# A Mamba and FP4 feed-forward layer: weights loaded with two adjacent rows per partition, conv in one piece, weights rounded between the first scans

## The chip, the cores and the metric

The kernel runs on the 8 cores of one Trainium2 chip. Each core takes two of the sixteen sequences and has the full weights; the cores don't talk to each other. The metric is the device time of the slowest core in microseconds. The engines are called as in the profile: PE (TensorE), DVE (VectorE), ACT (ScalarE), POOL (GpSimd) and SP (SyncE, which here only issues DMAs).

## What is computed

Layer normalisation of x, then two branches of the normalised xn that are added to x: a Mamba block and a feed-forward network whose inputs and weights are rounded to a 4-bit grid in blocks of 16.

```python
xz = einsum('bld,ed->ble', xn, in_proj_w); x_in, z = split(xz, 2)
x_in = silu(causal_conv(x_in, conv_w, taps=4) + conv_b)
dbc = einsum('bld,ed->ble', x_in, x_proj_w)        # delta_in (256), B (16), C (16)
delta = softplus(einsum('bld,ed->ble', delta_in, dt_proj_w) + dt_proj_b)
h = exp(delta * A) * h + delta * B * x_in          # scan over 256 tokens, 256 channels x 16 states
y = einsum(h, C) + D * x_in
mamba = einsum('ble,de->bld', y * silu(z), out_proj_w)
fp4(v): scale = max|block of 16| / 6; grid(v / scale) * scale
ffn = fp4(silu(fp4(xn) @ fp4(w_gate).T) * (fp4(xn) @ fp4(w_up).T)) @ fp4(w_down).T
out = x + mamba + ffn
```

x is (16, 256, 128), the inner width of Mamba 256, that of the network 352. Everything is float32.

## The kernel before

The program is written by hand for each engine: every engine runs its list in the written order and waits on semaphores, so what stands where in a list decides what waits for what.

*Layout.* A core has 512 tokens. The 256 channels lie in two halves of 128 partitions. The scan runs over 8 steps (n), each one half and four states (j), so 32 scans of 128 x 512. For each scan ACT makes exp(dt * A) in PSUM (`dA_ps`), and dbx = dt * x * B is made by DVE in step 0 (from `b_bank`, B spread over the partitions by a matmul of PE) and by POOL in the steps 1 to 7 (from `b_rows`, B spread by DMAs through DRAM). PE turns the states, ACT copies them (`hT`), PE sums over the states with C.

*Front.* SP issues x, x_proj, in_proj, the conv taps, five loads of the network's weights, the small weights, and A_log; then a store of zeros (`c_dram`) that later gets C on its diagonals. ACT issues dt_proj. DVE normalises x (to `xn`). PE turns dt_proj and in_proj weights (line 764 and 766; it waits for taps and in_proj together, `conv_in`), turns xn, multiplies dt_proj with x_proj into `deltaT` (line 770), and makes the in_proj product of half 1 (`made["x"]`). Half 1 gets its conv on DVE (lines 509 and 514), half 0 gets it on PE: ACT scales the in_proj weights by the taps (line 356), PE turns them, ACT copies them (`convT`), and one product of four matmuls makes the half (line 798). ACT takes silu of both (lines 376 and 379), PE makes the delta product (line 804), ACT softplus (`dt`, line 383), PE the product for B and C (line 807), ACT its copy `bc_rows` (line 386). From `bc_rows` SP stores and spreads B and C, and PE spreads B for step 0 (`b_over_partitions`). DVE makes u = dt * x (line 534) and then dbx and the scans.

*Rounding.* Rounding to the grid takes, for the weights (`W_`, 1,120 columns), for xn (`X_`, 512) and later for the hidden values (`H_`, 1,408): the largest of each block, three small operations on scales (DVE); a product with the reciprocal (`by_rcp`, POOL); the exponent, a lower bound, an addition and a subtraction (DVE and POOL); a product with the scale (`by_scale`, POOL). PE then turns the weights (`turn_gate_up`, `turn_down`), ACT copies them (gateT, upT: line 395), and PE's b matmuls 2 and 3 stand behind `turn_gate_up(1)` in its list. ACT's exponentials for the third and fourth scan stand behind its copy of upT.

Of the kernel before, what the change touches and what calls it, by code (L numbers as in the profile page):

```python
# [50 lines left out]
def mamba_ffn_program(nc, x, in_proj_w, conv_w, conv_b, x_proj_w, dt_proj_w, dt_proj_b, A_log, D,  # L51
# [11 lines left out]
    with ExitStack() as ctx:  # L63
# [79 lines left out]
        conv_in = sem("conv_in")  # L143
        delta_in = sem("delta_in")
# [817 lines left out]
```

## Time and profile before

| | |
|---|---|
| median of 3 runs | 94.81 us (94.35 to 95.6) |
| the profiled execution | 94.14 us |
| its span on the slowest core (core 6) | 92.3 us |
| spans of the eight cores | 90.0 to 92.3 us |
| busy in the span | PE 71.9, DVE 73.3, ACT 59.9, POOL 57.5 us |

The span is the time from the first to the last instruction of a core. The time of an execution is 1.84 us above the longest span. The groups of rows below give a start and a duration in us, counted from the start of the span. An instruction's duration includes what it waits once it has been started, for instance for memory that another engine holds. In brackets stands how long its engine had been idle, and what it waited for.

### The profile page before, as it was taken

To read this page: it belongs to the slowest core of one execution; us is meant where nothing else is said; L and a number is where in the kernel's file an instruction comes from. 1 tells how busy PE (TensorE), PEld (TensorE's weight loads), DVE (VectorE), ACT (ScalarE), POOL (GpSimd) and SP (SyncE) were. 2 spreads that over 40 slices of the span, in tenths; PEclk is the share of its full clock that TensorE was granted. 3 is DMA by queue.
4 is the path that set the end of the run, shared out by engine and by line. 5 is a ranking of instruction groups with operands and counts; after the bars stand their busy time and mean duration, and the time that the engine had idled before them with its cause. 6 is when DMAs were issued, how large, how long until landed. Compare 5 with 4: busy or idle time off the path is not lost.

```text
span 92.3 us, 1503 instructions; the slowest of 8 cores (90.0 to 92.3 us)
## 1 busy us (share of the span) xinstructions
PE 71.9 (78%) x569; PEld 49.1 (53%) x569; DVE 73.3 (79%) x98; ACT 59.9 (65%) x105; POOL 57.5 (62%) x36
## 2 busy tenths in 40 slices
PE   3952999999599998987297089697595897998370
PEld 2220975532234534665285077586493896985260
DVE  0078274997978780499999999999999989999960
ACT  5012552979914999998755757687978999772000
POOL 6600017309799894992970879999589999930000
PEclk9999999999999999999759755799999999999999
DMA  1979910000018799868970000049000000000004
GB/s 36 274 183 248 408 75 0 0 0 0 0 28 232 236 176 344 209 181 277 312 300 32 0 7 0 0 105 346 11 0 0 0 0 0 7 0 0 0 0 114
DMA packets 6258, 9.56 MB, mean 104 GB/s; under 512 B 1510, under 2 KB 4556, under 8 KB 6124
## 3 DMA queue, kind: packets, MB, share of 16 engines
q1 hardware_dynamic: 5980, 9.22, 33.0%
q10 hardware_dynamic: 272, 0.26, 0.9%
q8 instruction: 4, 0.07, 0.3%
q14 instruction: 2, 0.02, 0.1%
HBM read 8.07 MB, written 1.41 MB: 103 GB/s over the span
## 4 chain that ended last, share of the span: by engine, by line
POOL 32%; DMA 17%; PE 14%; issue 13%; DVE 9%; ACT 5%; SPq 5%; POOLq 3%; DVEq 0%
POOL dbx L687 27%; DMA b_rows<-bc_rows_dram 8%; DMA conv_col<-in_L_attn_conv_w 8%; PE misc_ps L754 5%; DVE dbx L570 4%; DVE hs L554 4%; PE dA_ps L770 3%; POOL fp_quotients L235 3%; POOL fp_quotients L225 3%; POOLq L63 3%; PE misc_ps L877 2%; SPq L295 2%; DMA bc_rows_dram<-bc_rows 2%; PE y_ps L748 1%; ACT L380 1%
## 5 line engine op out<-in xcount | busy, mean ns | idle before, releaser
L687 POOL TENSOR_TENSOR dbx<-u,b_rows 128x1024 f32<-128x1024 f32 x14 | 34.9, 2522 | 3.9 <-DMA b_rows<-bc_rows_dram 3.3
L554 DVE TENSOR_TENSOR_SCAN hs<-dA_ps,dbx 128x512 f32<-128x512 f32 x32 | 37.0, 1203 | 0.5 <-ACT dA_ps L330 0.3
L717 PE MATMUL turn_ps<-ident,hs 128*128 128x128 f32 x112 | 18.5, 316 | 9.5 <-DVE hs L554 9.1
L330 ACT ACTIVATE dA_ps<-dt,A_col 128x510 f32<-128x510 f32 x32 | 21.7, 693 | 4.7 <-DVE hs L554 4.6
L717 PEld LDWEIGHTS turn_ps<-ident,hs 128*128 128x128 f32 x112 | 15.6, 200 | 12.4 <-DVE hs L554 10.5
L337 ACT COPY hT<-turn_ps 128x512 f32<-128x512 f32 x28 | 15.3, 588 | 3.5 <-PE turn_ps L717 3.4
L742 PE MATMUL y_ps<-hT,c_diag 128*32 128x128 f32 x224 | 8.9, 311 | 0.0
L225 POOL TENSOR_TENSOR fp_quotients<-fp_values,ffn_scale 128x1120 f32<-128x1120 f32 x1 | 2.1, 2096 | 9.8 <-DVE ffn_scale L223 9.8
L742 PEld LDWEIGHTS y_ps<-hT,c_diag 128*32 128x32 f32 x224 | 7.0, 148 | 1.4 <-issue 0.5
L760 PE MATMUL misc_ps<-ident 128*128 128x512 f32 x4 | 3.8, 1101 | 1.5 <-POOL ident L648 1.5
L463 DVE BATCH_NORM_STATS2 stats<-x_sb 128x6 f32<-128x128 f32 x4 | 0.9, 281 | 4.9 <-DMA x_sb<-in_L_attn_x 4.9
L225 POOL TENSOR_TENSOR fp_quotients<-fp_values,qh_scale 128x1408 f32<-128x1408 f32 x1 | 2.6, 2588 | 3.2 <-DVE qh_scale L223 3.2
L561 DVE TENSOR_TENSOR fp_values<-fp_values,misc_ps 128x352 f32<-128x352 f32 x3 | 1.6, 521 | 3.8 <-PE misc_ps L754 3.6
L570 DVE TENSOR_TENSOR dbx<-hs,b_rows 128x512 f32<-128x512 f32 x4 | 4.1, 1056 | 0.0
L754 PE MATMUL misc_ps<-xnT,inT 128*128 128x512 f32 x6 | 3.7, 704 | 0.0
L229 POOL TENSOR_TENSOR qx<-qx,qx_step 128x512 f32<-128x512 f32 x1 | 2.3, 2277 | 2.3 <-DVE qx_step L228 2.3
L754 PE MATMUL misc_ps<-xnT,convT 128*128 128x512 f32 x8 | 3.6, 592 | 0.0
L235 POOL TENSOR_TENSOR fp_quotients<-fp_quotients,qh_scale 128x1408 f32<-128x1408 f32 x1 | 2.6, 2593 | 1.6 <-DVE fp_quotients L233 1.6
L770 PE MATMUL dA_ps<-dtwT,xp_nat 128*128 128x256 f32 x8 | 3.4, 571 | 0.0
L872 PE MATMUL misc_ps<-downT,hqT 128*128 128x128 f32 (+1 forms) x24 | 3.0, 274 | 0.0
L342 ACT ACTIVATE rstd<-meanvar 128x4 f32<-128x4 f32 x1 | 0.2, 206 | 4.2 <-DVE meanvar L466 4.2
L224 DVE TENSOR_REDUCE ffn_scale<-fp_values 128x70 f32<-128x1120 f32 x1 | 1.3, 1319 | 2.0 <-DMA fp_values<-in_L_ffn_w_down 2.0
(148 smaller groups left out, 130.8 us busy)
## 6 DMA issues: line engine op xcount, KB each, us to landing
b_rows<-bc_rows_dram SPq DMA_DIRECT2D x10, 512.0 KB, 6.8
c_diag_dram<-c_diag SPq DMA_DIRECT2D x1, 1024.0 KB, 6.4
c_diag<-c_diag_dram SPq DMA_DIRECT2D x2, 512.0 KB, 10.0
x_sb<-in_L_attn_x SPq DMA_DIRECT2D x1, 256.0 KB, 4.1
dtw_nat<-in_L_attn_dt_proj_w ACTq DMA_DIRECT2D x1, 256.0 KB, 3.8
xp_nat<-in_L_attn_x_proj_w SPq DMA_DIRECT2D x1, 256.0 KB, 5.1
in_nat<-in_L_attn_in_proj_w SPq DMA_DIRECT2D x1, 256.0 KB, 5.2
out<-x_sb SPq DMA_DIRECT2D x2, 128.0 KB, 1.9
```

Source lines behind the costliest of these rows:

```text
L225: by_rcp = lambda eng, sc, src, q: eng.tensor_tensor(blk(q), blk(src), wide(sc, 2), ALU.mult)
L235: by_scale = lambda eng, sc, q: eng.tensor_tensor(blk(q), blk(q), wide(sc, 1), ALU.mult)
L330: act.activation(cols(dA_ps[j % 2][:, :]), cols(dt[:, half, :]), ACT.Exp, scale=A_col[:, half, s:s + 1]).then_inc(exp_done, 1)
L337: act.copy(hT[:, n % 2, 4 * q:4 * q + 4, :].rearrange("p o d -> p (o d)"), turn_ps[q % 2][:, :]).then_inc(hT_moved, 1)
L554: dve.tensor_tensor_scan(out=hs[n % 3][:, TOK * j:TOK * j + TOK], data0=dA_ps[j % 2][:, :], data1=dbx[n % 3][:, j, :], initial=0.0, op0=AL ...
L570: dve.tensor_tensor(prod[:, j, :], hs[(STEPS - 1) % 3][:, TOK * j:TOK * j + TOK], c_rows[:, j, :], ALU.mult).then_inc(multiplied, 1)
L687: pool.tensor_tensor(dbx[n % 3][:, 2 * p:2 * p + 2, :], u[:, half, :].unsqueeze(1).broadcast_to([P, 2, TOK]), b_rows[:, SG * sg + 2 * p:SG ...
L717: last = pe.transpose(turn_ps[q % 2][:, o * P:o * P + P], cols[:, 4 * q + o, :], ident[:, :])
L742: last = pe.matmul(y, lhsT=by_off(c_diag[:, sg, :])[:, off, :], rhs=hT[:, n % 2, off, :], start=False, stop=(n in (NSG - 1, STEPS - 2) and ...
L754: last = pe.matmul(ps, lhsT=l, rhs=r, start=(k == 0), stop=(k == len(lhs) - 1))
L760: pe.matmul(misc_ps[0][:, :], lhsT=ident[:, :], rhs=ident[:, :].unsqueeze(1).broadcast_to([P, TILES, P]), start=True, stop=True)
L770: return pe.matmul(dA_ps[0][:, DI * kb:DI * kb + DI], lhsT=xp_nat[:, c, kb * P:kb * P + P], rhs=dtwT[:, c, :], start=(c == 0), stop=(c == 1))
```

## The change

What it does:

- x_proj, dt_proj, the taps, the vectors and A_log are loaded so that a partition gets two adjacent rows (channels 2p and 2p + 1 in place of p and p + 128); the halves are now even and odd channels, and where columns are channels PE reads every other one (`halved`). The three vectors go straight to their columns, without a transpose. The first half of in_proj is laid out alike.
- SP's list: taps right behind x, then x_proj and the small weights, then the network's weights; the zero store behind a wait for all of these. in_proj, the vectors and A_log are now issued by ACT. Each load has its own semaphore.
- One more warm-up matmul of 256 columns on PE. Both delta weight products of a half in one go. The small weights are turned between the two delta matmuls (`turn_small`), and ACT copies them behind both silus.
- DVE copies xnT and `bc_rows` in ACT's place, runs the conv without operations between its four, and starts the weights' scales behind it. xn is rounded by DVE alone, with the fused operations `step_up` and `step_off`.
- The weights are rounded by DVE alone too: exponent ahead of the first dbx, `step_up` behind the first scan, both `step_off` behind the second. dbx and scan alternate in step 0 in place of two and two. POOL keeps `by_rcp` and `by_scale`, x first.

The core of the diff:

```diff
 @block.sync
             sp.dma_start(x_sb[:, :, :], x_t).then_inc(x_loaded, 16)
-            sp.dma_start(xp_nat[:, :, :], x_proj_w[0:DI, :].rearrange("(c p) k -> p c k", p=P)).then_inc(delta_in, 16)
-            sp.dma_start(in_nat[:, :, :], in_proj_w.rearrange("(c p) k -> p c k", p=P)).then_inc(conv_in, 16)
-            sp.dma_start(conv_col[:, :, :], conv_w.rearrange("(c p) o k -> p c (o k)", p=P)).then_inc(conv_in, 16)
+            sp.dma_start(conv_col[:, :, :], conv_w.rearrange("(p c) o k -> p c (o k)", c=2)).then_inc(taps_in, 16)
+            sp.dma_start(xp_nat[:, :, :], x_proj_w[0:DI, :].rearrange("(p c) k -> p c k", c=2)).then_inc(xp_in, 16)
+            sp.dma_start(xp_bc_nat[:, :], x_proj_w[DI:DI + 2 * STATES, :]).then_inc(small_in, 16)
+            sp.dma_start(wo_nat[:, :], out_proj_w).then_inc(small_in, 16)
...
+            sp.wait_ge(ffn_in, 16 * 5)
             sp.wait_ge(c_sb_zeroed, 1)
             sp.dma_start(c_dram, c_diag[:, :, :]).then_inc(c_zeroed, 16)
 @block.scalar
+            act.dma_start(in_nat[:, :, :].rearrange("p (g h) k -> p g h k", g=2),
+                          in_proj_w.rearrange("(g p h) k -> p g h k", g=2, h=2)).then_inc(in_in, 16)
+            for i, src in enumerate((conv_b, dt_proj_b, D)):
+                act.dma_start(channel_cols[:, i, :], src.rearrange("(p c) -> p c", c=2)).then_inc(cols_in, 16)
+            act.dma_start(A_col[:, :, :], A_log.rearrange("(p c) s -> p c s", c=2)).then_inc(a_in, 16)
...
             act.activation(x_in[:, 0, :], misc_ps[0][:, :], ACT.Silu, bias=convb_col[:, 0:1]).then_inc(x_done, 1)
+            act.wait_ge(turned_small, 1)
+            act.copy(small_T[:, :], dA_ps[1][:, 0:4 * STATES + DI]).then_inc(moved_small, 1)
             act.preload_act_table_set("softplus")
 @block.gpsimd
+            pool.wait_ge(qx_v, 4)
+            by_rcp(pool, *X_[0:3]).then_inc(qx_p, 1)
             pool.wait_ge(qw_v, 4)
             by_rcp(pool, *W_[0:3]).then_inc(qw_p, 1)
...
+            pool.wait_ge(qx_v, 7)
+            by_scale(pool, X_[0], X_[2]).then_inc(qx_p, 1)
+            pool.wait_ge(qw_v, 7)
+            by_scale(pool, ffn_scale[:, :, 0:3 * P // QBLK], W_gate[0]).then_inc(qw_p, 1)
             pool.wait_ge(qw_v, 8)
 @block.tensor
             pe.wait_ge(moved_deltaT, 1)
             for i, k in enumerate((1, 0)):
+                if i == 1:
+                    turn_small()
                 pe.wait_ge(x_done, i + 1)
```

How the lists read. First DVE, ahead of u. `conv_x` is the conv of half 1, `ffn_scale` and `fp_quotients`, `fp_steps` belong to the weights, `qx_scale`, `qx`, `qx_step` to xn. Before, from the reduction over xn to the end of the conv:

```order
L224 TENSOR_REDUCE qx_scale<-xn 128x32
L224 TENSOR_REDUCE ffn_scale<-fp_values 128x70
L221 TENSOR_SCALAR ffn_scale<-ffn_scale 128x70
L222 RECIPROCAL ffn_scale<-ffn_scale 128x70
L223 TENSOR_SCALAR ffn_scale<-ffn_scale 128x70
L509 TENSOR_SCALAR conv_x<-misc_ps,conv_col 128x512
L221 TENSOR_SCALAR qx_scale<-qx_scale 128x32
L514 SCALAR_TENSOR_TENSOR conv_x<-misc_ps,conv_col,conv_x 128x2x255
L222 RECIPROCAL qx_scale<-qx_scale 128x32
L514 SCALAR_TENSOR_TENSOR conv_x<-misc_ps,conv_col,conv_x 128x2x254
L223 TENSOR_SCALAR qx_scale<-qx_scale 128x32
L514 SCALAR_TENSOR_TENSOR conv_x<-misc_ps,conv_col,conv_x 128x2x253
```

Of the change, from the end of the conv to u:

```order
L508 SCALAR_TENSOR_TENSOR conv_x<-misc_ps,conv_col,conv_x 128x2x253
L232 TENSOR_SCALAR qx_step<-qx 128x512
L230 TENSOR_REDUCE ffn_scale<-fp_values 128x70
L227 TENSOR_SCALAR ffn_scale<-ffn_scale 128x70
L228 RECIPROCAL ffn_scale<-ffn_scale 128x70
L229 TENSOR_SCALAR ffn_scale<-ffn_scale 128x70
L235 SCALAR_TENSOR_TENSOR qx<-qx_step,qx 128x512
L236 SCALAR_TENSOR_TENSOR qx<-qx_step,qx 128x512
L523 MEMSET dA_ps 128x2 x2
L530 TENSOR_TENSOR u<-dt,x_in 128x512
```

The weights' four scale operations stood ahead of the conv, and stand behind it now, with the rounding of xn (L235, L236) behind them and u at the end.

Next DVE from u to the last scan of step 0 (`hs` is what a scan writes). Before:

```order
L534 TENSOR_TENSOR u<-dt,x_in 128x512
L230 TENSOR_TENSOR fp_quotients<-fp_steps,fp_quotients 128x384
L543 TENSOR_TENSOR dbx<-u,y_ps 128x512
L543 TENSOR_TENSOR dbx<-u,misc_ps 128x512
L554 SCALAR_TENSOR_TENSOR hs<-dA_ps,dbx 128x512 x2
L543 TENSOR_TENSOR dbx<-u,turn_ps 128x512 x2
L554 SCALAR_TENSOR_TENSOR hs<-dA_ps,dbx 128x512 x2
```

Of the change:

```order
L530 TENSOR_TENSOR u<-dt,x_in 128x512
L532 TENSOR_SCALAR bc_rows<-y_ps 32x512
L232 TENSOR_SCALAR fp_steps<-fp_quotients 128x1120
L541 TENSOR_TENSOR dbx<-u,y_ps 128x512
L552 SCALAR_TENSOR_TENSOR hs<-dA_ps,dbx 128x512
L235 SCALAR_TENSOR_TENSOR fp_quotients<-fp_steps,fp_quotients 128x1120
L541 TENSOR_TENSOR dbx<-u,misc_ps 128x512
L552 SCALAR_TENSOR_TENSOR hs<-dA_ps,dbx 128x512
L236 SCALAR_TENSOR_TENSOR fp_quotients<-fp_steps,fp_quotients 128x384
L236 SCALAR_TENSOR_TENSOR fp_quotients<-fp_steps,fp_quotients 128x736
L541 TENSOR_TENSOR dbx<-u,turn_ps 128x512
L552 SCALAR_TENSOR_TENSOR hs<-dA_ps,dbx 128x512
```

The addition (L235) and the subtractions (L236) of the weights stand between the scans, ahead of the third dbx.

Last POOL, from its first rounding to the dbx of the later steps. Before:

```order
L225 TENSOR_TENSOR fp_quotients<-fp_values,ffn_scale 128x1120
L225 TENSOR_TENSOR qx<-xn,qx_scale 128x512
L229 TENSOR_TENSOR qx<-qx,qx_step 128x512
L230 TENSOR_TENSOR qx<-qx_step,qx 128x512
L235 TENSOR_TENSOR fp_quotients<-fp_quotients,ffn_scale 128x384
L230 TENSOR_TENSOR fp_quotients<-fp_steps,fp_quotients 128x736
L235 TENSOR_TENSOR fp_quotients<-fp_quotients,ffn_scale 128x384
L235 TENSOR_TENSOR fp_quotients<-fp_quotients,ffn_scale 128x352
L235 TENSOR_TENSOR qx<-qx,qx_scale 128x512
L687 TENSOR_TENSOR dbx<-u,b_rows 128x1024 x6
```

Of the change:

```order
L231 TENSOR_TENSOR qx<-xn,qx_scale 128x512
L231 TENSOR_TENSOR fp_quotients<-fp_values,ffn_scale 128x1120
L238 TENSOR_TENSOR qx<-qx,qx_scale 128x512
L238 TENSOR_TENSOR fp_quotients<-fp_quotients,ffn_scale 128x384 x2
L238 TENSOR_TENSOR fp_quotients<-fp_quotients,ffn_scale 128x352
L686 TENSOR_TENSOR dbx<-u,b_rows 128x1024 x6
```

Four additions and subtractions are gone from POOL; xn comes ahead of the weights in both products.

## Rows read from the trace of the kernel before

**Rows 1.** cores: span in us and mean granted TensorE clock

```profile
core 6: 92.3 us, clock 0.945
...
core 7: 91.2 us, clock 0.922
```

**Rows 2.** chain that ended last, in order of time: start us, us, what

```profile
2.28 7.04 DMA conv_col<-in_L_attn_conv_w
```

**Rows 3.** stretches of core 6: busy us (instructions) by engine, PEclk, DMA share, GB/s

```profile
40.20:92.30 52.10, 37.51 (x470) 31.80 (x468) 48.46 (x50) 34.33 (x60) 34.22 (x14) 0.90 0.22 73
```

**Rows 4.** timeline of core 6, ACT: start us, us, engine, line, operation, [idle before]

```profile
20.01 0.69 ACT L379 ACTIVATE x_in<-misc_ps,small_T 128x512 f32<-128x512 f32 x1 [0.51 <-PE misc_ps L754]
...
22.01 0.69 ACT L383 ACTIVATE dt<-y_ps,small_T 128x512 f32<-128x512 f32 x1
...
24.01 0.57 ACT L386 COPY bc_rows<-y_ps 32x512 f32<-32x512 f32 x1
...
29.41 0.45 ACT L395 COPY upT<-turn_ps 128x352 f32<-128x352 f32 x1
```

**Rows 5.** timeline of core 6, DVE

```profile
8.40 0.69 DVE L224 TENSOR_REDUCE qx_scale<-xn 128x32 f32<-128x512 f32 x1
...
11.05 1.32 DVE L224 TENSOR_REDUCE ffn_scale<-fp_values 128x70 f32<-128x1120 f32 x1 [1.96 <-DMA fp_values<-in_L_ffn_w_down]
...
13.26 0.20 DVE L223 TENSOR_SCALAR ffn_scale<-ffn_scale 128x70 f32<-128x70 f32 x1
...
17.45 0.74 DVE L514 SCALAR_TENSOR_TENSOR conv_x<-misc_ps,conv_col,conv_x 128x506 f32<-128x506 f32 x1
...
23.64 1.61 DVE L230 TENSOR_TENSOR fp_quotients<-fp_steps,fp_quotients 128x384 f32<-128x384 f32 x1
...
25.86 0.69 DVE L543 TENSOR_TENSOR dbx<-u,y_ps 128x512 f32<-128x512 f32 x1 [0.61 <-PE y_ps L831]
...
27.25 2.33 DVE L554 TENSOR_TENSOR_SCAN hs<-dA_ps,dbx 128x512 f32<-128x512 f32 x2
...
46.34 1.60 DVE L221 TENSOR_SCALAR qh_scale<-qh_scale 128x88 f32<-128x88 f32 x1
...
59.62 1.60 DVE L232 SCALAR_TENSOR_TENSOR fp_quotients<-fp_steps,fp_quotients 128x1408 f32<-128x1408 f32 x1
```

**Rows 6.** timeline, ACT and DVE: four rows of core 7, one of core 3

```profile
18.77 0.69 ACT L379 ACTIVATE x_in<-misc_ps,small_T 128x512 f32<-128x512 f32 x1 [0.24 <-PE misc_ps L754]
...
29.66 0.46 ACT L395 COPY upT<-turn_ps 128x352 f32<-128x352 f32 x1
...
10.29 0.69 DVE L224 TENSOR_REDUCE qx_scale<-xn 128x32 f32<-128x512 f32 x1
...
46.59 0.21 DVE L221 TENSOR_SCALAR qh_scale<-qh_scale 128x88 f32<-128x88 f32 x1
...
10.27 0.69 DVE L224 TENSOR_REDUCE qx_scale<-xn 128x32 f32<-128x512 f32 x1
```

**Rows 7.** timeline of core 6, POOL

```profile
13.55 2.10 POOL L225 TENSOR_TENSOR fp_quotients<-fp_values,ffn_scale 128x1120 f32<-128x1120 f32 x1 [9.76 <-DVE ffn_scale L223]
...
27.96 1.59 POOL L235 TENSOR_TENSOR fp_quotients<-fp_quotients,ffn_scale 128x384 f32<-128x384 f32 x2
...
43.20 4.68 POOL L687 TENSOR_TENSOR dbx<-u,b_rows 128x1024 f32<-128x1024 f32 x2 [1.82 <-DMA b_rows<-bc_rows_dram]
```

**Rows 8.** DMA issues of core 6: operation, count, KB, median us to landing

```profile
x_sb<-in_L_attn_x SPq DMA_DIRECT2D x1, 256.0 KB, 4.1
...
dtw_nat<-in_L_attn_dt_proj_w ACTq DMA_DIRECT2D x1, 256.0 KB, 3.8
```

**Rows 9.** timeline of core 6, PE

```profile
13.47 1.54 PE L754 MATMUL misc_ps<-xnT,inT 128*128 128x512 f32 x2
...
16.37 3.60 PE L754 MATMUL misc_ps<-xnT,convT 128*128 128x512 f32 x8
```

**Rows 10.** a stretch of core 7, before x landed there; columns as in 3

```profile
4.80:6.70 1.90, 0.51 (x1) 0.00 (x0) 0.00 (x0) 0.00 (x0) 0.00 (x0) 1.00 0.89 242
```

More of the change, by code:

```diff
@@ L142, in mamba_ffn_program @@
         x_loaded = sem("x_loaded")
[L143 to L144 removed]
+        in_in = sem("in_in")
+        taps_in = sem("taps_in")
+        cols_in = sem("cols_in")
+        xp_in = sem("xp_in")
+        dtw_in = sem("dtw_in")
         small_in = sem("small_in")
@@ L384, in _ @@
             act.preload_act_table_set("natural_log_exp_and_others")
-            act.wait_ge(made["bc"], 1)
-            act.copy(bc_rows[:, :], y_ps[0][0:2 * STATES, :]).then_inc(moved["bc"], 1)
             def softplus_1():
@@ L491, in scales @@
                 small_shrink(dve, sc).then_inc(s, 1)
-            def rounders(s, q, stp):
-                exponent(dve, q, stp).then_inc(s, 1)
-                dve.wait_ge(s, 5)
-                rounder(dve, stp).then_inc(s, 1)
             dve.wait_ge(ln_step, 16)
             largest(dve, *X_[0:2]).then_inc(qx_v, 1)
-            dve.wait_ge(ffn_in, 16 * 5)
-            dve.wait_ge(pad_zeroed, 2)
-            scales(qw_v, ffn_scale, W_[1])
+            dve.wait_ge(made["xnT"], 1)
+            dve.wait_ge(pad_zeroed, 1)
+            dve.tensor_scalar(xnT[:, :, PAD:PAD + SEQ], seqs(turn_ps[0][:, :]), 1.0, None, ALU.mult).then_inc(moved["xnT"], 1)
+            for k in range(1, TAPS):
+                dve.wait_ge(qx_v, k)
+                (small_scale, small_rcp, small_shrink)[k - 1](dve, qx_scale).then_inc(qx_v, 1)
+            dve.wait_ge(taps_in, 16)
             dve.wait_ge(made["x"], 1)
@@ L534, in _ @@
             dve.tensor_tensor(u[:, 0, :], dt[:, 0, :], x_in[:, 0, :], ALU.mult).then_inc(u_done[0], 1)
-            dve.wait_ge(qw_v, 7)
-            round_off(dve, *W_gate).then_inc(qw_v, 1)
+            dve.wait_ge(made["bc"], 1)
+            dve.tensor_scalar(bc_rows[:, :], y_ps[0][0:2 * STATES, :], 1.0, None, ALU.mult).then_inc(moved["bc"], 1)
+            dve.wait_ge(qw_p, 1)
+            exponent(dve, *W_[2:]).then_inc(qw_v, 1)
             def first_dbx(j):
@@ L590, in _ @@
                 for j in range(SG):
-                    if n == 0 and j % 2 == 0:
+                    if n == 0:
                         first_dbx(j)
-                        first_dbx(j + 1)
                     scan(n, j)
+                    if n == 0 and j == 0:
+                        dve.wait_ge(qw_v, 5)
+                        step_up(dve, *W_[2:]).then_inc(qw_v, 1)
+                    if n == 0 and j == 1:
+                        dve.wait_ge(qw_v, 6)
+                        step_off(dve, *W_gate).then_inc(qw_v, 1)
+                        step_off(dve, *W_up_down).then_inc(qw_v, 1)
                     if n == 5 and j == 3:
@@ L776, in _, with delta_weights @@
             last.then_inc(made["xnT"], 1)
+            def delta_weights(kb):
+                for c in range(2):
+                    last = pe.matmul(dA_ps[0][:, DI * kb:DI * kb + DI], lhsT=halved(xp_nat[:, c, :])[:, kb, :],
+                                     rhs=dtwT[:, c, :], start=(c == 0), stop=(c == 1))
+                return last
+            pe.wait_ge(xp_in, 16)
             pe.wait_ge(moved_dtw, 1)
-            for kb, c in ((0, 0), (0, 1), (1, 0)):
-                delta_weights(kb, c)
+            delta_weights(0)
             plain = xnT[:, :, PAD:PAD + SEQ]
@@ L787, in _ @@
             turn(y_ps[0], [tap_nat[:, k, :] for k in range(TAPS)]).then_inc(turned_taps, 1)
[L788 to L796 removed]
+            delta_weights(1).then_inc(turned_delta, 1)
             pe.wait_ge(moved_taps, 1)
```

102 lines of the change are left out of this document (39 added, 63 removed).

## The prediction

> **What bounds the kernel now.** I read the page for where its slowest core sits, the cores' spans, the chain of waits from its start, one row of stretches, and then the timelines of the front on DVE, ACT, POOL and PE. In [rows 1] the reader is to see that core 6 ends last (92.3 us) and that core 7, 1.1 us shorter, is close. The chain starts with one long wait [rows 2]: the conv taps land 7.04 us after their issue at 2.28, and PE holds its first weight transposes for them. From 40.2 us on it is DVE that sets the end: 48.46 of 52.10 us busy [rows 3], in an order that the change leaves alone. So the question for every edit is: when does that last stage start?
>
> The stage starts behind ACT. After the copy of upT (29.41 on core 6, [rows 4]) ACT runs two exponentials, softplus, copies, silus and table loads without a free moment, and only then the first exponential of the next step. Nothing behind that copy is changed. So I price the change by the start of this copy, and add what differs behind it.
>
> One thing behind it differs. On core 6 the small scaling at 46.34 took 1.60 us; the same instruction on core 7 took 0.21 [rows 5, 6]. POOL ran dbx products from 43.20 to 47.88 on core 6 [rows 7]: DVE waited out the one in flight. These products were late because their b_rows were. With b_rows issued earlier (bc_rows ends at 22.7 instead of 24.6, below) and POOL free of roundings, POOL's three pairs (4.68 each) run back to back from its last scaling and are over before the small scaling comes. That gives core 6 back 1.4 us, core 7 nothing.
>
> **The change, part by part.** All times are of core 6 until the last step, each from the start of an operation.
>
> *Loads.* Taps land right behind x instead of behind 768 KB, the in_proj load has its own wait, so the weight transposes are done by 8 us, before xn. The stall of [rows 2] is gone. What is late next is xn itself: it is complete at 8.40 [rows 5]. Six DMA issues now stand on ACT ahead of its first logarithm; at about 0.5 us each they end near 3.7, and x lands only at 0.74 + 4.1 [rows 8]: free. The zero store waits for the weights' loads and is needed only by SP's stores behind bc_rows, over ten us later: free. The extra warm-up matmul (about 0.9 us at the pace of the first four) lies in front of loads that haven't landed: free.
>
> *Front of DVE.* From xn: reduction 0.69 (9.09), the xnT copy now on DVE, priced as a 512-column operation, 0.69 (9.78), the in_proj product. That took 1.54 on core 6 with part of it slow; at the pace of the conv product (3.60 for eight) two are 0.9, with filling 1.1 [rows 9]. Conv on DVE can start at 10.9 instead of 15.05; four operations at 0.74 [rows 5] end it at 13.9. PE's conv product starts 2.9 us behind the in_proj product before [rows 9]; without the small transposes some 2.4, so at 12.2, and silu of half 0 starts at 15.8 instead of 20.01 [rows 4]: 4.2 us gained up to here.
>
> *dt.* Small weights are now turned between the two delta matmuls and copied by ACT behind the silu. PE: conv ends 15.8, first delta matmul 0.9, transposes 0.6, so 17.3; copy 0.45 (as upT's 352 columns), table load 1.28, and dt at 19.0, done at 19.7 (before 22.70, [rows 4]). Of the 4.2 us 3.0 are left.
>
> *DVE between conv and u.* Here the order of rows matters. Behind conv DVE has the exponent of x (0.45), the whole scale chain of the weights (11.05 to 13.46 before: 2.41, [rows 5]), which before ran in the idle time ahead of conv, and step_up and step_off of x (0.69 each). Scales end at 16.76, step_up at 17.45. Now POOL's product of the weights with their reciprocal (2.10, [rows 7]) is waiting, and two such operations don't run together: the rounding of 384 columns at 23.64 took 1.61 where its size costs 0.56, since POOL was in an operation of its own [rows 5]. So step_off waits to 19.55 and ends at 20.25. Then POOL's scaling of x (736 columns take 1.59, [rows 7]: 1.1) and u are released within 0.1 us of each other. I take POOL first: u 21.3 to 22.0. The other way it is 1.0 less. bc_rows, now DVE's and behind u, 0.69: 22.7 (before 24.58 on ACT). Of 4.2 us 1.9 are left. Bounds of this part: with no such blocking u starts with dt, and bc_rows ends at 21.1.
>
> *Between bc_rows and upT.* Before: 24.58 to 29.41, 4.8 us. Now the weights' rounding stands between the scans. bc_rows to the first dbx 1.28 (24.58 to 25.86); dbx 0.69; scan 1.17; step_up of 1,120 columns 1.31; dbx and scan 1.86; step_off 0.56 + 0.92; POOL's scalings of gate and up 0.8 each; PE's transposes up to the copy 0.65 (28.76 to 29.41). The 1.31 and its like are the line through 512 columns at 0.69 and 1,408 at 1.60 [rows 5]. Sum 10.0 us, so upT is copied at 32.7. The weights' exponent is hidden in the 1.28. While PE waits for gate and up, the third and fourth b matmul wait behind them in its queue, and so DVE's third dbx and ACT's third exponential: the delay is everybody's. This is where the gain goes: 5.2 us more here against 1.9 us gained. DVE's own rounding is not much dearer than before; it has moved from a place where DVE could do it during ACT's table loads to one where each step waits for the last.
>
> *Sum.* Core 6: 32.7 − 29.41 = +3.3, − 1.4 = +1.9, span 94.2. But the front now hangs on xn, no longer on the taps, and xn isn't equally early everywhere. On core 7 xn was ready at 10.29, 1.89 behind core 6, and on core 3 at 10.27 [rows 6]. Before it didn't show, because the taps came later still. Now each step is 1.89 later there: upT at 34.6 against 29.66 [rows 6], +4.9, span 91.2 + 4.9 = 96.1. That is +3.8 on the slowest core. The profiled execution took 94.14 us for its span of 92.3, so 97.9; the median of the runs is 0.7 above that execution. I add about half of it: **98.2 us**.
>
> *A page against the rows.* Rows: dtw (ACT's queue) landed 3.8 us after its issue, x (SP's queue, same size, same moment) 4.1 [rows 8]. The Trainium skill, DMA: Bandwidth & Descriptors, section "Queues, rings and completion order", says that each DMA engine takes turns between the queues' rings, a packet at a time. By that rule the in_proj load, now on ACT's queue, shares the engines with x instead of following it.
>
> **Rivals.**
> 1. *x later still, or PE slow (0.17).* in_proj is issued at 1.3 on the other queue and moves while x does. If all its 256 KB pass before x is complete, then at core 7's 242 GB/s [rows 10] x is 1.1 us later, all on the path: 99.3. Or the in_proj product runs at core 6's pace, 0.5 us, with the delta weights ahead of it: 98.7 to 99.5. For it: ACT's queue now holds more than dtw. Against: dtw beside x was there before. The page's rule above would give this 99.3.
> 2. *x early on every core (0.20).* xn's moment varied by 1.9 us between cores [rows 5, 6]. If the new order puts it near 8.4 on all, core 6's sum holds: 94.14 + 1.9 = 96.0; with u ahead of POOL 95.0. Not slower by more than 2%.
> 3. *Blocking costs little (0.08).* As the forecast with bc_rows 1.6 us earlier: 96.6.
> 4. *The other side: the roundings hide (0.05).* If the weights were ready before the second scan, upT would be copied when the front allows, and the front's gain would stand: 4.2 us on core 6, on core 7 about 1.1 (silu at 18.77 before, [rows 6], 17.7 then): 94.14 − 1.1 − 1.1 = 91.9. It decides at 4.8 us between bc_rows and upT; the sum of rows is 10.0, and the waits are in DVE's order, so more than half of the terms would have to be wrong.
>
> **How the numbers follow.** The forecast has 0.50; the rivals 0.17, 0.20, 0.08, 0.05. About 2% is what a measurement of this kernel can tell from no change: 92.9 to 96.7. Slower: 0.50 + 0.17 + half of rival 3 = 0.71, rounded 0.72; same: rival 2 and the rest, 0.23; faster 0.05. The range goes from rival 2's middle, 95.6, to rival 1 with some spread, 100.2; the forecast's own range is 97.0 to 98.9.
>
> **What would show it.** Taps no longer in the chain; xnT copied at about 9.1 on early cores and 11.0 on late ones; silu of half 0 near 15.8 and 17.7; step_off of x longer than 2 us while POOL multiplies the weights; bc_rows ending near 22.7 and 24.6; upT copied at 32.7 and 34.6, about 10 us later; DVE's third dbx waiting for PE for some us; small scaling at 0.2 us on every core. The forecast is wrong if x lands early on all cores, if step_off of x takes 0.7, or if upT follows bc_rows by under 8 us.

## The result and the profile after

| | before | after |
|---|---|---|
| median of 4 runs each | 94.58 us | 101.22 us (100.88 to 102.79) |
| ratio | | 1.068, 95% interval 1.063 to 1.073 |
| span of the slowest core in the profile (core 6 in both) | 92.3 us | 99.4 us |
| spans of the eight cores | 90.0 to 92.3 | 95.5 to 99.4 |

The change is slower, as forecast, but by 6.6 us where 3.6 were forecast. The cores' spans and clocks of the changed kernel, the two longest and the shortest:

```profile
core 2: 99.2 us, clock 0.880
...
core 5: 95.5 us, clock 0.893
core 6: 99.4 us, clock 0.781
```

The span rose by 7.1 us on core 6. Its timelines say in which stretch. First DVE and ACT up to `bc_rows` (start us, us, engine, line, operation, idle before):

```profile
9.73 0.69 DVE L230 TENSOR_REDUCE qx_scale<-xn 128x32 f32<-128x512 f32 x1
...
19.36 0.69 DVE L235 SCALAR_TENSOR_TENSOR qx<-qx_step,qx 128x512 f32<-128x512 f32 x1
20.08 2.47 DVE L236 SCALAR_TENSOR_TENSOR qx<-qx_step,qx 128x512 f32<-128x512 f32 x1
...
22.75 1.48 DVE L530 TENSOR_TENSOR u<-dt,x_in 128x512 f32<-128x512 f32 x1
24.15 0.67 DVE L532 TENSOR_SCALAR bc_rows<-y_ps 32x512 f32<-32x512 f32 x1
```

```profile
18.65 0.69 ACT L379 ACTIVATE x_in<-misc_ps,channel_cols 128x512 f32<-128x512 f32 x1 [0.30 <-PE misc_ps L753]
20.29 0.42 ACT L381 COPY small_T<-dA_ps 128x320 f32<-128x320 f32 x1 [0.96 <-PE dA_ps L804]
...
22.03 0.69 ACT L385 ACTIVATE dt<-y_ps,channel_cols 128x512 f32<-128x512 f32 x1
```

Silu of half 0 starts 1.36 us earlier than in [rows 4], dt at the same moment as there: the 3.38 us between the two (2.00 before) are ACT's copy `small_T`, for which it waits 0.96 us.

Behind `bc_rows`, ACT, then DVE, of the changed kernel:

```profile
34.18 0.45 ACT L394 COPY gateT<-turn_ps 128x352 f32<-128x352 f32 x1 [8.86 <-PE turn_ps L826]
34.98 0.45 ACT L394 COPY upT<-turn_ps 128x352 f32<-128x352 f32 x1 [0.35 <-PE turn_ps L826]
...
46.73 1.30 ACT L335 ACTIVATE dA_ps<-dt,A_col 128x510 f32<-128x510 f32 x2
```

```profile
36.98 0.69 DVE L541 TENSOR_TENSOR dbx<-u,turn_ps 128x512 f32<-128x512 f32 x1 [4.44 <-PE turn_ps L839]
...
47.93 2.33 DVE L552 TENSOR_TENSOR_SCAN hs<-dA_ps,dbx 128x512 f32<-128x512 f32 x2
...
54.09 0.21 DVE L227 TENSOR_SCALAR qh_scale<-qh_scale 128x88 f32<-128x88 f32 x1
```

The scan at 47.93 is the first of the second step. Before, on core 6, it stood here:

```profile
40.18 2.33 DVE L554 TENSOR_TENSOR_SCAN hs<-dA_ps,dbx 128x512 f32<-128x512 f32 x2
```

So the 7.1 us of core 6 divide like this (ends of `bc_rows`: 24.01 + 0.57 and 24.15 + 0.67):

| stretch of core 6 | before | after | more |
|---|---|---|---|
| start to end of `bc_rows` | 24.58 | 24.82 | 0.24 |
| to the start of the copy of upT | 4.83 | 10.16 | 5.33 |
| to the first scan of the second step | 10.77 | 12.95 | 2.18 |
| to the end | 52.12 | 51.47 | −0.65 |

The third line is the one that the prediction left as it was. The page and the stretches say what happened to PE there. The granted clock by slices of 2.5 us, of the changed kernel:

```profile
PEclk9999679999955555799888568855588888888887
```

Its stretches (busy us of PE, PEld, DVE, ACT, POOL, then PEclk):

```profile
24.00:29.00 5.00, 4.12 (x8) 1.49 (x8) 4.27 (x6) 1.32 (x3) 0.00 (x0) 0.85 0.36 102
29.00:34.00 5.00, 1.55 (x4) 0.50 (x3) 3.44 (x5) 0.00 (x0) 2.21 (x2) 0.50 0.82 205
34.00:42.00 8.00, 8.00 (x19) 4.07 (x19) 3.71 (x4) 6.27 (x11) 8.00 (x6) 0.55 0.89 253
```

And the kernel before:

```profile
24.00:29.00 5.00, 4.34 (x12) 1.88 (x13) 4.29 (x5) 1.90 (x4) 4.43 (x5) 1.00 0.25 52
29.00:34.00 5.00, 5.00 (x18) 2.13 (x17) 3.89 (x5) 4.88 (x10) 4.74 (x4) 1.00 0.82 242
34.00:40.00 6.00, 5.64 (x22) 3.52 (x22) 2.15 (x5) 5.94 (x11) 4.80 (x3) 1.00 0.90 239
```

PE waits for the roundings from about 30 to 33 us. On core 6 it is granted 0.50, the lower of its two levels (1.2 GHz), from about 27 us, behind a first wait of 1.93 us ahead of the b matmuls, until 41 us. The moment of the fall isn't the same everywhere: on cores 2 and 4 the clock is still 1.00 when the long wait begins and falls within it, near 32 and 30 us. But on all eight cores the third and fourth b matmul, the first work behind the gate and up transposes, take 3.78 us at 0.50. Everything behind the copy of upT needs PE just then: b matmuls, turns, the z and gate products. In the changed kernel, on core 6:

```profile
24.88 1.12 PE L839 MATMUL y_ps<-bc_rows,ident 32*128 32x512 f32 x2 [1.93 <-DVE bc_rows L532]
...
33.30 1.65 PE L826 MATMUL turn_ps<-ident,fp_quotients 128*128 128x128 f32 x6 [3.44 <-POOL fp_quotients L238]
34.88 3.78 PE L839 MATMUL turn_ps<-bc_rows,ident 32*128 32x512 f32 x4
```

### The profile page after: what moved, and what is told of

Read it like the earlier page. It is cut to its first block, busy times and chain, and to the rows that moved or that the text cites. A ratio compares the mean times of both kernels' runs of the same rounds, so it can differ in the third digit from the quotient of the medians.

```text
span 99.4 us, 1508 instructions; the slowest of 8 cores (95.5 to 99.4 us)
## 1 busy us (share of the span) xinstructions
PE 81.0 (82%) x570; PEld 55.1 (55%) x570; DVE 74.6 (75%) x101; ACT 60.1 (60%) x103; POOL 52.8 (53%) x33
## 4 chain that ended last, share of the span: by engine, by line
PE 30%; POOL 29%; issue 16%; DVE 8%; DMA 7%; ACT 3%; POOLq 2%; DVEq 0%
POOL dbx L686 21%; DMA in_nat<-in_L_attn_in_proj_w 7%; PE misc_ps L753 5%; POOL fp_quotients L238 5%; PE turn_ps L716 5%; PE y_ps L741 4%; PE misc_ps L885 3%; PE misc_ps L880 3%; DVE hs L552 3%; PE dA_ps L777 3%; POOL fp_quotients L231 3%; POOLq L63 2%; DVE u L530 1%; DVE dbx L541 1%; ACT L382 1%
## 5 line engine op out<-in xcount | busy, mean ns | idle before, releaser
L716 PE MATMUL turn_ps<-ident,hs 128*128 128x128 f32 x112 | 20.1, 337 | 7.1 <-DVE hs L552 7.0
L716 PEld LDWEIGHTS turn_ps<-ident,hs 128*128 128x128 f32 x112 | 16.7, 196 | 10.6 <-DVE hs L552 8.2
L741 PE MATMUL y_ps<-hT,c_diag 128*32 128x128 f32 x224 | 10.0, 339 | 0.0
L741 PEld LDWEIGHTS y_ps<-hT,c_diag 128*32 128x32 f32 x224 | 7.8, 148 | 1.4 <-issue 1.3
L238 POOL TENSOR_TENSOR fp_quotients<-fp_quotients,ffn_scale 128x384 f32<-128x384 f32 (+1 forms) x3 | 3.0, 1025 | 8.1 <-DVE fp_quotients L236 8.1
L231 POOL TENSOR_TENSOR qx<-xn,qx_scale 128x512 f32<-128x512 f32 x1 | 1.1, 1056 | 8.0 <-DVE qx_scale L229 8.0
L541 DVE TENSOR_TENSOR dbx<-u,turn_ps 128x512 f32<-128x512 f32 x2 | 1.3, 674 | 4.4 <-PE turn_ps L839 4.4
L826 PE MATMUL turn_ps<-ident,fp_quotients 128*128 128x128 f32 (+1 forms) x6 | 1.6, 421 | 3.4 <-POOL fp_quotients L238 3.4
L826 PEld LDWEIGHTS turn_ps<-ident,fp_quotients 128*128 128x128 f32 (+1 forms) x6 | 1.0, 212 | 5.3 <-POOL fp_quotients L238 5.3
L839 PE MATMUL turn_ps<-bc_rows,ident 32*128 32x512 f32 x4 | 3.8, 1096 | 0.0
```

Source lines behind the costliest of these rows:

```text
L231: by_rcp = lambda eng, sc, src, q: eng.tensor_tensor(blk(q), blk(src), wide(sc, 2), ALU.mult)
L238: by_scale = lambda eng, sc, q: eng.tensor_tensor(blk(q), blk(q), wide(sc, 1), ALU.mult)
L716: last = pe.transpose(turn_ps[q % 2][:, o * P:o * P + P], cols[:, 4 * q + o, :], ident[:, :])
L741: last = pe.matmul(y, lhsT=by_off(c_diag[:, sg, :])[:, off, :], rhs=hT[:, n % 2, off, :], start=False, stop=(n in (NSG - 1, STEPS - 2) and ...
L839: pe.matmul(b_bank(s)[:, :], lhsT=ident[0:2 * STATES, s:s + 1].broadcast_to([2 * STATES, P]), rhs=bc_rows[:, :], start=True, stop=True).th ...
```

## The experiments

Theory: the move of the weights' rounding between the first scans costs nearly all, 5.2 us by DVE's chain and the rest by PE's half clock, which it brings about. Rivals: the front of the change (later loads, xn on the path) carries much of the loss; POOL's lock on DVE is on the path. Ratios are to the kernel before on the same chip; the change has 1.068.

### 1. The weights' rounding put back

```diff
+            scales(qw_v, ffn_scale, W_[1])
             dve.wait_ge(taps_in, 16)
             dve.wait_ge(made["x"], 1)
...
+            exponent(dve, *W_[2:]).then_inc(qw_v, 1)
+            rounder(dve, W_[3]).then_inc(qw_v, 1)
+            round_up(dve, *W_[2:]).then_inc(qw_v, 1)
...
-                        step_up(dve, *W_[2:]).then_inc(qw_v, 1)
-                        step_off(dve, *W_gate).then_inc(qw_v, 1)
-                        step_off(dve, *W_up_down).then_inc(qw_v, 1)
```

> The changed kernel with one part undone: the network's weights are rounded as before (their scales ahead of the conv on DVE, exponent, bound and addition before u, the first subtraction behind bc_rows on DVE, the rest on POOL, two dbx and two scans at a time). xn is still rounded by DVE alone, and loads, conv and the front are those of the change. If the move of the weights' rounding between the first scans is what costs (my theory, now with TensorE's clock added to it: in the changed kernel it is granted 0.50 of full speed from about 27 to 41 us on core 6, behind an idle time that the rounding makes), upT is copied about 5 us behind the end of bc_rows, the granted clock stays near 1.0 there, and the time is 94 to 95.5 us, 0 to 1% off the kernel before. If instead the later loads and xn on the path carry a good part of the 6.6 us, it stays at 97 us or more.

POOL's operations go back to their old order too. Measured: 94.79 us, ratio 0.999 (0.995 to 1.003). The whole loss is gone with this one part. (The other parts aren't free for that: experiment 4 takes 1.4 us off the change by undoing the loads, experiment 7 more off this kernel; gains and losses cancel here.) On core 1, its slowest, `bc_rows` starts at 24.43 and upT is copied at 29.74; granted clock 1.00 in the same stretches:

```profile
24.43 0.67 DVE L542 TENSOR_SCALAR bc_rows<-y_ps 32x512 f32<-32x512 f32 x1
...
29.74 0.46 ACT L398 COPY upT<-turn_ps 128x352 f32<-128x352 f32 x1
```

```profile
29.00:34.00 5.00, 4.79 (x22) 2.43 (x20) 3.89 (x5) 4.58 (x10) 4.17 (x4) 1.00 0.79 221
34.00:40.00 6.00, 5.64 (x20) 3.19 (x19) 2.41 (x4) 5.94 (x10) 4.66 (x3) 1.00 0.94 258
```

### 2. That part alone, in the kernel before

```diff
+                    if n == 0 and j == 0:
+                        dve.wait_ge(qw_v, 5)
+                        step_up(dve, *W_[2:]).then_inc(qw_v, 1)
+                    if n == 0 and j == 1:
+                        dve.wait_ge(qw_v, 6)
+                        step_off(dve, *W_gate).then_inc(qw_v, 1)
+                        step_off(dve, *W_up_down).then_inc(qw_v, 1)
```

> The kernel before with that one part alone: exponent of the weights behind u, the addition behind the first scan, both subtractions behind the second, dbx and scan alternating, the scaling of xn ahead of that of the weights on POOL. Loads, conv, front and bc_rows on ACT are those of before. My theory: bc_rows to upT grows from 4.8 to about 10 us and TensorE falls to half its clock there, so the first scan of the second step comes 7 to 8 us later, and the time is 101 to 102.5 us (ratio 1.07 to 1.08). If only DVE's chain counts and not the clock: 99.8 us (1.055). If the front of the change carries half of the loss: under 98 us.

The old bound, addition and subtractions of the weights are gone from DVE and POOL, and POOL scales xn ahead of the weights. Measured: 101.69 us, ratio 1.074 (1.068 to 1.080). This part alone makes the kernel as slow as the whole change. On its slowest core, 3, `bc_rows` is at 23.54 and upT at 34.27, 10.16 us behind its end, and the clock:

```profile
23.54 0.57 ACT L386 COPY bc_rows<-y_ps 32x512 f32<-32x512 f32 x1 [1.06 <-PE y_ps L755]
...
34.27 0.45 ACT L395 COPY upT<-turn_ps 128x352 f32<-128x352 f32 x1 [0.67 <-PE turn_ps L819]
```

```profile
34.00:42.00 8.00, 8.00 (x17) 3.73 (x16) 3.71 (x4) 6.52 (x11) 8.00 (x5) 0.50 0.94 227
```

### 3. PE kept busy while it waits

```diff
+            pe.matmul(turn_ps[1][:, :], lhsT=ident[:, :], rhs=..., start=True, stop=True)
             pe.wait_ge(moved["bc"], 1)
...
+            for _ in range(5):
+                pe.matmul(turn_ps[1][:, :], lhsT=ident[:, :], rhs=..., start=True, stop=True)
             turn_gate_up(0)
```

> The changed kernel with six matmuls more on TensorE, of the warm-up's kind, into a bank that is free: one ahead of its wait for bc_rows, five ahead of its wait for the scaled gate weights. No work that counts is moved. If the half clock behind bc_rows costs 2 to 3 us on the path (theory), the granted clock between 27 and 41 us rises from 0.50 to about 1.0, the third and fourth b matmuls take about 2 us together in place of 3.78, and the time is 98.2 to 99.2 us. If the clock is off the path, or falls for another reason than TensorE's idle time, it stays at 101.2 us.

Measured: 98.36 us, ratio 1.043 (1.036 to 1.050): 2.5% or 2.4 us faster than the change, with more work on PE. Its five executions took 96.65 to 99.15 us, and the profiled one is the fastest, so the size of the gain is less certain than that there is one. The clock of its slowest core, and the same b matmuls as above, now 1.98 us:

```profile
PEclk9999579999999999999996699999999999999999
```

```profile
33.24 1.98 PE L839 MATMUL turn_ps<-bc_rows,ident 32*128 32x512 f32 x4
```

```profile
33.35 0.45 ACT L394 COPY upT<-turn_ps 128x352 f32<-128x352 f32 x1 [0.35 <-PE turn_ps L826]
...
44.12 2.33 DVE L552 TENSOR_TENSOR_SCAN hs<-dA_ps,dbx 128x512 f32<-128x512 f32 x2
```

On that core (0) upT at 33.35 and the second step at 44.12 are 10.77 apart, what it was before, and so on seven of the eight cores. (On core 2, where the clock fell once more at 33 us, they are 11.40 apart.) So the third line of the table is the half clock: with the clock kept up, nothing of it is left. Core 0 allows a direct comparison, since its `bc_rows` ended at 23.50 in the change and ends at 23.52 here: its span fell from 98.8 to 94.9 us. Between the end of `bc_rows` and upT 9.83 us are left of 10.16, so that stretch hardly hangs on the clock.

### 4. The loads on SP's queue

```diff
             sp.dma_start(conv_col[:, :, :], conv_w.rearrange("(p c) o k -> p c (o k)", c=2)).then_inc(taps_in, 16)
+            sp.dma_start(in_nat[:, :, :].rearrange("p (g h) k -> p g h k", g=2),
+                          in_proj_w.rearrange("(g p h) k -> p g h k", g=2, h=2)).then_inc(in_in, 16)
...
             sp.dma_start(ffn_nat[:, 6 * P:WQ], w_down).then_inc(ffn_in, 16)
+            for i, src in enumerate((conv_b, dt_proj_b, D)):
+                sp.dma_start(channel_cols[:, i, :], src.rearrange("(p c) -> p c", c=2)).then_inc(cols_in, 16)
+            sp.dma_start(A_col[:, :, :], A_log.rearrange("(p c) s -> p c s", c=2)).then_inc(a_in, 16)
```

The same loads are gone from ACT's list.

> The changed kernel with its loads on SP's queue: in_proj behind the taps, the three vectors and A_log behind the network's weights; only dt_proj stays on ACT's queue. If loads on the second queue, and those of 8 byte pieces among them, are what makes x and in_proj late (x lands 5.4 to 5.8 us after its issue on four cores, 3.9 to 4.1 on the others; in_proj 7.3 on core 6), in_proj lands by about 7 us and x within 4.5 us of its issue on all cores, and the time is 99 to 100 us. If x is late on every second core for another reason (it was so before too, on other cores), x stays at 5.4 to 5.8 on some cores and the time at 100.8 to 101.5 us.

Measured: 99.77 us, ratio 1.054 (1.046 to 1.062). The time is in the range expected of early loads, but x isn't early: it still lands late, on other cores (5.4 to 5.6 us on 0, 3, 4 and 7; 3.9 to 4.1 on the others). in_proj lands earlier, 4.5 to 6.2 us behind its issue against 6.7 to 7.5, and so does x_proj, 5.3 to 7.0 against 7.1 to 8.3. Core 6 of the change, then core 7 of this kernel, the slowest of each:

```profile
in_nat<-in_L_attn_in_proj_w ACTq DMA_DIRECT2D x1, 256.0 KB, 7.3
xp_nat<-in_L_attn_x_proj_w SPq DMA_DIRECT2D x1, 256.0 KB, 8.3
```

```profile
in_nat<-in_L_attn_in_proj_w SPq DMA_DIRECT2D x1, 256.0 KB, 6.2
xp_nat<-in_L_attn_x_proj_w SPq DMA_DIRECT2D x1, 256.0 KB, 6.5
```

### 5. Only the vectors and A_log on SP's queue

```diff
             sp.dma_start(ffn_nat[:, 6 * P:WQ], w_down).then_inc(ffn_in, 16)
+            for i, src in enumerate((conv_b, dt_proj_b, D)):
+                sp.dma_start(channel_cols[:, i, :], src.rearrange("(p c) -> p c", c=2)).then_inc(cols_in, 16)
...
```

A_log's load stands behind them, and all four are gone from ACT's list.

> The changed kernel with only the three vectors and A_log moved to SP's queue, behind the network's weights; in_proj stays on ACT's queue behind dt_proj. It splits the 1.45 us that both moves gave together. If the small pieces of the vectors in the queue make in_proj late, it lands by 6.2 us or less, and the time is 99.8 us. If it is late because two queues share the engines, it still lands 6.7 to 7.5 us after its issue, and the time is 100.8 to 101.3 us.

Measured: 101.71 us, ratio 1.069 (1.059 to 1.078). in_proj, still on ACT's queue, takes 5.5 to 8.1 us to land, x_proj 5.9 to 8.3. So moving the small pieces gives nothing that can be seen, and the 1.4 us of experiment 4 go to the place of in_proj. (The two intervals just touch. Whether in_proj's own landing or x_proj's counts, these runs don't separate.)

### 6. Rounding put back and loads on SP

The diffs of 1 and 4 together.

> Both undone together: the weights rounded as before, and in_proj, the vectors and A_log loaded through SP's queue (the two edits of the runs before this one, 94.79 us and 99.77 us alone). If the later loads cost the same there, since the front stays on the path, 1.4 us come off 94.8: 93.3 us (ratio 0.985). If the front is then bound by DVE, which waits for the network's weights ahead of the conv, in_proj comes early for nothing and it stays at 94.8 us.

Measured: 94.47 us, ratio 0.993 (0.988 to 0.998), between the two expectations. That is 0.6 us below experiment 1 in place of the loads' 1.4, and since the intervals overlap, even this gain isn't shown.

### 7. As 6, with the small weights turned early

```diff
             delta_weights(1).then_inc(turned_delta, 1)
+            turn_small()
             pe.wait_ge(moved_taps, 1)
...
+            act.wait_ge(turned_small, 1)
+            act.copy(small_T[:, :], dA_ps[1][:, 0:4 * STATES + DI]).then_inc(moved_small, 1)
             act.wait_ge(cols_in, 48)
```

> As the kernel above, and the small weights are turned ahead of the conv product and copied by ACT ahead of both silus, as in the kernel before. In the changed kernel dt follows the silu of half 0 by 3.38 us, before by 2.00: if that 1.4 us is on the path, dt comes 1.4 us earlier, DVE's idle time ahead of u (0.8 to 1.4 us) is used up, and the time falls by another 0.8 to 1.4 us, to 92.0 to 92.5 us. If DVE's chain of roundings ahead of u is the bound already, no change: 93.3 us.

Measured: 93.29 us, ratio 0.981 (0.973 to 0.989): 1.9% below the kernel before, where experiment 6 was 0.7% below it; that it is a full 2% isn't shown. The expected 92.0 to 92.5 us counted from 93.3 us, and experiment 6 had come out at 94.47; the step itself, about 1.1 us, is of the size expected, with intervals that just touch. dt follows silu of half 0 by 1.98 to 2.00 us on every core.

### 8. The taps first, nothing else

```diff
             sp.dma_start(x_sb[:, :, :], x_t).then_inc(x_loaded, 16)
+            sp.dma_start(conv_col[:, :, :], conv_w.rearrange("(c p) o k -> p c (o k)", p=P)).then_inc(conv_in, 16)
...
```

The same line is gone from its place behind in_proj.

> The kernel before with one edit: the conv taps are issued right behind x. The chain of waits of before begins with 7.04 us for them, and TensorE's transposes of in_proj start at 9.2 to 9.4 us. Theory: on the cores where x lands late (xn ready at about 10.3 us) the taps were hardly later than xn, so these cores gain 0.3 us or less and the others about 1.5; the slowest core sets the time: 94.0 to 94.6 us (ratio 0.995 to 1.0). If the stall of the chain is worth its length on every core: 93.2 us or less.

Measured: 94.81 us, ratio 0.998 (0.993 to 1.003). The ratio is the theory's, its reason isn't quite: the stall was handed on. The chain of this kernel, on core 2, begins with another load,

```profile
1.78 6.68 DMA xp_nat<-in_L_attn_x_proj_w
...
9.62 0.73 PE y_ps L748 x3
```

and in_proj lands 5.8 to 7.3 us after its issue, where it took 4.4 to 5.6. Its transposes start at 9.62 on this core; before, with the wait for the taps [rows 2], the taps landed at 9.32. PE's transposes need x_proj, in_proj and the taps, and go on when the last of them has landed, whichever it is.

### 9. The clock on the fast version

Experiment 7, and:

```diff
+            pe.matmul(turn_ps[1][:, 0:DI], lhsT=ident[:, :], rhs=..., start=True, stop=True)
             pe.wait_ge(moved["bc"], 1)
```

> As the fastest so far (weights rounded as before, loads on SP, small weights turned ahead of the conv product), with one matmul of 256 columns more on TensorE ahead of its wait for bc_rows. In that kernel's profile two cores of eight (0 and 2) fell to half the clock after TensorE had waited 0.8 us for bc_rows, and copied upT 7.0 us behind bc_rows in place of 5.3. If the added matmul keeps the clock up, all cores need 5.3, and the slowest core gains 0.4 to 0.6 us: 92.7 to 92.9 us. If the fall has another cause, 93.3 us.

Measured: 93.09 us, ratio 0.981 (0.976 to 0.986). All eight cores now copy upT 5.3 us behind `bc_rows` (start to start), as expected, but the time is that of experiment 7: in this profile the slowest core is late for other reasons (x 5.6 us, half clock in the front). A gain of 0.5 us isn't shown.

### 10. The fused operations in the old place

```diff
-            rounder(dve, W_[3]).then_inc(qw_v, 1)
...
-            round_up(dve, *W_[2:]).then_inc(qw_v, 1)
+            step_up(dve, *W_[2:]).then_inc(qw_v, 1)
...
-            round_off(dve, *W_gate).then_inc(qw_v, 1)
+            step_off(dve, *W_gate).then_inc(qw_v, 1)
+            step_off(dve, *W_up_down).then_inc(qw_v, 1)
```

> As the run before this one, with the change's fused operations for the weights, but placed where the kernel before has its own: exponent and addition ahead of u, both subtractions on DVE behind bc_rows. DVE's chain ahead of u is 0.74 us shorter and POOL loses an operation of 1.74 us; behind bc_rows DVE has 0.54 + 0.92 us of subtractions where it waited 1.3 us for the first b. The fused operations are not what made the change slow, their place is: 92.3 to 92.7 us. If the fused operations themselves cost (a third input, waits for POOL), 93 us or more.

Measured: 93.41 us, ratio 0.983 (0.977 to 0.989). The expected 92.3 to 92.7 us didn't come. By its number the time falls to the rival, "93 us or more", but experiment 9 without the fused operations was above 93 too, so that bound decides nothing. Against 9 the intervals overlap: neither a gain nor a cost of the fused operations is shown. In this place they leave a kernel at 0.983; between the scans they went with 1.068 and 1.074. Loads and small weights differ as well between these kernels, but experiments 4 to 7 put only some 2% on those: their place is what counted.

### 11. Only the first of the added matmuls

The first hunk of experiment 3 without the second.

> The changed kernel with only the first of the six added matmuls: one of 512 columns ahead of the wait for bc_rows, none ahead of the wait for the gate weights. If the clock falls behind the first wait (1.7 to 1.9 us of idle time ahead of the b matmuls) and would otherwise stay up, this gives most of what six gave: 98.5 to 99.5 us. If the long wait for the gate weights is enough by itself, the clock falls there instead and the time is 100.5 to 101.2 us.

Measured: 101.56 us, ratio 1.065 (1.057 to 1.073), no gain. On core 5, its slowest, PE had 0.8 us of idle time ahead of b, was busy from 26 to 30 us, and the clock fell within that time:

```profile
26.00:28.00 2.00, 2.00 (x6) 0.73 (x5) 1.26 (x3) 0.02 (x1) 0.00 (x0) 1.00 0.13 33
28.00:30.00 2.00, 2.00 (x4) 0.46 (x2) 2.00 (x3) 0.00 (x0) 0.00 (x0) 0.58 0.52 88
30.00:32.00 2.00, 0.30 (x1) 0.00 (x0) 1.90 (x3) 0.00 (x0) 0.00 (x0) 0.50 0.96 197
```

On the other seven cores PE had no such idle time ahead of b any more, and there the clock was 1.00 until the long wait for the gate weights had begun. It fell within that wait or at its end, and upT was 12.7 to 14.4 us ahead of the second step, as in the change. So the second half of the expectation holds: the long wait is enough by itself, and has to be filled. Whether the matmul ahead of b is needed as well wasn't tried. Why on core 5 the fall shows ahead of the long wait stays open.

### 12. xn rounded ahead of the weights' scales

```diff
+            dve.wait_ge(qx_v, 5)
+            step_up(dve, *X_[2:]).then_inc(qx_v, 1)
+            dve.wait_ge(qx_v, 6)
+            step_off(dve, *X_[2:]).then_inc(qx_v, 1)
             dve.wait_ge(ffn_in, 16 * 5)
             dve.wait_ge(pad_zeroed, 2)
             scales(qw_v, ffn_scale, W_[1])
```

On POOL `by_scale` of xn stands ahead of `by_rcp` of the weights.

> The changed kernel with DVE's rounding of xn ahead of the weights' scales, and POOL's scaling of xn ahead of its product for the weights. The subtraction for xn, which took 2.47 us while POOL multiplied, then takes 0.69 us. My forecast put 1.6 us of the path on this block. The trace of the changed kernel says that it was hidden: on cores 0, 1, 4, 5 the blocked subtraction ends within 0.1 us of dt. So no more than 0.3 us come off, and POOL's product may now block u instead: 100.8 to 101.8 us. If the block was on the path: 99.6 to 100.2 us.

Measured: 101.20 us, ratio 1.066 (1.060 to 1.071), as the change. The subtraction takes 0.69 us now, and POOL, in its product of the weights from 21.14 to 23.24, holds u up in its place (core 7, the slowest but one; in the change u took 0.69 us on six cores):

```profile
18.05 0.69 DVE L236 SCALAR_TENSOR_TENSOR qx<-qx_step,qx 128x512 f32<-128x512 f32 x1
...
22.69 1.09 DVE L530 TENSOR_TENSOR u<-dt,x_in 128x512 f32<-128x512 f32 x1 [1.56 <-ACT dt L385]
```

## Why the prediction was right and wrong

*Right: the main step and its term.* "Sum 10.0 us" between `bc_rows` and upT was 10.16 (9.83 with the clock kept up, experiment 3), and experiments 1 and 2 show that this move carries the whole loss. The third dbx waits 4.44 us for PE, as said. The small scaling takes 0.21 us on core 6, where it took 1.60 [rows 5]; from the second step on, six cores need 50.7 to 50.8 us, where core 6 before needed 52.12, which is the 1.4 us of the forecast. Rival 4, that the roundings hide, fell on exactly that sum.

*Wrong: "Nothing behind that copy is changed. So I price the change by the start of this copy".* This is the step that failed. The instructions are the same, but PE's speed isn't: 2.18 us more on core 6, up to 3.6 on others (upT to the second step, core 0: 10.77 before, 14.38 after), and experiment 3 takes it away without touching the order. The traces of before had the warning: two products of one kind took 1.54 and about 0.9 us [rows 9], which the prediction used for the front alone. Nearer still, on cores 4, 5 and 7 of the kernel before upT was copied 6.2 to 6.3 us behind the end of `bc_rows` in place of 4.83, with 0.50 granted from about 26 us to near 30. It had said that PE would wait for gate and up, and did not ask at which clock PE would come back. The Trainium skill, TensorE: Matmul & The Clock Gate, Part 1, says that the clock is set by how busy PE has been lately, with half rate as the lower state; experiment 3 against the change agrees (1.98 and 3.78 us for the same four matmuls).

*The front: the sum about right on core 6, by luck, with terms that were off both ways.* On a late core `bc_rows` was forecast to end at 24.6 and ended at 24.82 on core 6; on the other three where x was late it ended at 23.50, 23.77 and 25.28 (cores 0, 4 and 2). On core 6 silu of half 0 came at 18.65, not 17.7: the in_proj product took 1.91 us at half clock and stood behind a delta product that had waited for x_proj's late load; rival 1's "PE slow" named that. dt came at 22.03, not 20.9. In return "step_off waits" cost nothing: it did take 2.47 us, but dt ended no earlier, on the early cores too (core 1: dt ends at 19.90, u starts at 19.93). Experiment 12 removes the block and gains nothing. On early cores silu was forecast at 15.8 and came at 15.83 to 16.35 on cores 1, 3 and 5, and `bc_rows` ended at 21.2 (core 1), 1.5 earlier than forecast, for the same reason. On core 7, whose xn was early too, silu came at 17.54 and `bc_rows` ended at 22.93; there the delta product ahead of it took 1.99 us against 1.14 on core 1.

*"What is late next is xn itself."* Half right. xn is late on about half of the cores in every kernel run here (x lands 3.7 to 4.6 us after its issue on some, 4.9 to 6.6 on others, and which ones changes from run to run); that carried the forecast from 1.9 to 3.8 us. But in_proj and x_proj are late as well, and the change made both later: experiments 4 and 5 put 1.4 us on in_proj's place in ACT's queue.

*Two queues.* Rival 1 had x later because in_proj moves beside it. x was not later: 5.4 to 5.8 us on late cores, before 5.6 to 6.0. in_proj itself was, 6.7 to 7.5 us against 4.4 to 5.6. The rule that rival 1 went by, of DMA engines that take turns between the queues (the Trainium skill, DMA: Bandwidth & Descriptors, section "Queues, rings and completion order"), allows this too, since in_proj on ACT's queue takes turns with the loads on SP's. The runs don't tell this from a mere lack of bandwidth.

*The end.* Core 6 needed 51.5 us from the second step on, core 7 before 50.8: 0.7 us that the forecast didn't have, at a granted clock of 0.75 from 48 us on. Core 7 had the same; on the other six cores it was 0.93 and the 0.7 us are missing. Late core forecast to measured: 0.4 (upT at 34.98, not 34.6) + 2.2 + 0.7 = 3.3, which are the spans 96.1 and 99.4. Core 2, which ends only 0.2 us earlier, shows the miss without that last term: 0.8 (upT at 35.44) + 2.3 behind the copy.

## What to carry to other kernels

When a change makes PE wait, price what PE does after the wait at half clock as well, unless the trace shows otherwise; here that price, 2.0 to 3.6 us, stood behind the place where the change ends, among instructions that it leaves alone. Work that an engine can do while others load tables or wait for loads costs more when it is put between steps that wait for each other, even with the same number of operations. And before a load is moved up because a chain begins with it, ask when the next one lands: here the stall went from the taps to in_proj and x_proj.

## What the runs showed of the hardware

- Filling PE's waits with six matmuls that compute nothing made the program 2.4 us faster (ratios 1.068 and 1.043).
- Even the fast kernels have cores that fall to half clock behind a wait of 0.8 us: on core 0 of experiment 7 the delta product took 3.51 us, on core 7 1.98. Cores 0 and 2 fell, the other six, with the same wait, did not; in experiment 9, where the wait was at most 0.16 us, none of the eight did.

```profile
24.32 3.51 PE L758 MATMUL misc_ps<-x_in,deltaT 128*128 128x512 f32 x4
```

```profile
25.42 1.98 PE L758 MATMUL misc_ps<-x_in,deltaT 128*128 128x512 f32 x4
```

- A load of 4 KB put ahead of in_proj and x_proj (experiment 8) went with a landing of in_proj 5.8 to 7.3 us behind its issue, where it took 4.4 to 5.6. Why isn't settled.
